# A vision tower on one core: the 192 features split into 128 and 64 instead of 96 and 96

## The chip, the cores and the metric

The kernel runs on one core of a Trainium2 chip, in one launch. The metric is device time in microseconds, from the program's start to its end. A core has five engines that each run their own queue in order: TensorE (PE in the profile, with its weight loads as PEld), VectorE (DVE), ScalarE (ACT), GpSimd (POOL) and SyncE (SP), which here issues most transfers. Everything is in fp32 but one int8 layer, which is computed in bf16. The profile records two matmuls for one fp32 product, and one for a transpose.

## The reference

16 images of 96x96x3 become 37 tokens each (36 patches and a class token) of 192 features. With LN the layer norm without gain, four blocks follow:

```python
h = tok(x, W, class_emb, pos_emb)            # patches @ W, + positions
h = h + linear_attention(LN(h))              # "A": elu+1, kv = k^T v
h = h + lora_attention(LN(h))                # "B": softmax; qkv has 8 low-rank experts, 2 of them gated
h = h + qk_norm_attention(LN(h))             # "C": q, k normed, softmax over the queries; + LN(h)
h = h + slim_block(LN(h))                    # "D", "D2": attention and MLP; second 8 images mix 3 widths
h = h + poly_attention(LN(h))                # "E": relu(1 + s + s^2/2), rows normed
h = h + int8_linear(LN(h))                   # "F"
h = h + norm(x + attention(x)), x = LN(h)    # "G", "G2": softmax, post norm
h = h + routed_experts(LN(h))                # "H": 8 experts of 768, best 2 of each token
```

Every attention has 12 heads of 16 features. q, k and v come from one matrix of 192x576 and, but in G, a projection of 192x192 follows.

## The kernel before, in words

The 16 images are two halves q = 0, 1 of 8 images, and a half is 4 pairs. A pair lies on 101 partitions: image one on rows 0 to 36, image two on rows 64 to 100 (GAP = 64). h, xn, x2 and yt hold tokens on partitions. nT, oT and qT hold features on partitions in two tiles of 96 features; nT and oT have a row of ones as 97th, by which a bias, packed as 97th row of the weights, enters each product.

The work of a half is cut into phases, written by all engines from one list, SCHEDULE, which the string ORDER interleaves by hand: each engine does its part of the phases in this order, and no engine goes ahead of it. An attention layer of a half has these phases. T: TensorE transposes xn into two banks, ScalarE and VectorE copy them to nT, and in layers B, C, D, E and G copy each image's 37 columns three times over into nrep (888 columns). F: key and query products of 296 columns (feature_job); the keys are copied once per head with a mask (kblk), 6 times by ScalarE for tile 0 and in one operation by VectorE for tile 1. S: per image and tile a product of the queries with 6 heads' masked keys, 222 columns; then maxima, subtraction (VectorE) and exponential (ScalarE), pair by pair. W: values, computed per image on 111 rows (3 heads times 37 keys) with nrep as stationary operand, and masked into vblk by VectorE. X: the scores are transposed, 4 groups of 3 heads per pair, and copied to et. O: et against vblk, 4 groups per image, 51 columns with the sum of the row as 17th column of each head; VectorE divides. Z: transposes to oT. P: projection; VectorE adds to h and takes the statistics of the next norm. GpSimd computes the root (its power), ScalarE normalises to xn, and the next layer's T of this half can go.

C has instead of F the phases K (rows of q and k), R (normed and transposed) and N (column softmax). B has G (gate and down product), H (gates transposed and spread over the low-rank rows). D2 has U and V, its two MLP products with 12 hidden tiles' worth of banks f1 and the mixing of hidden values on VectorE. H has G (gate) and C (places of tokens in the experts' slots).

PSUM banks are given to jobs in turn (job_order); start_job waits until the bank's last user was read. keep_busy puts products of the identity in front of phases in which TensorE waited (IDLE_T, IDLE_R, IDLE_O); their numbers are fixed. After the tower the routed experts run in 17 tiles of 128 slots with their own loop (turn_x, fc1, fc2), gathered and added by indirect transfers. fc1 there splits the 192 features into 128 and 64, and holds the 64 on both partition halves.

## Time and profile before

| what | us |
|---|---|
| median of 3 runs | 560.99 |
| lowest, highest | 554.48, 569.63 |
| the profiled execution | 554.48 |
| its span in the trace | 552.4 |

The profiled execution is the lowest of the three. The span is from the first to the last instruction; what the time has more lies around it. TensorE's mean granted clock was 0.942 of full speed (1.0 is 2.4 GHz, 0.5 is 1.2 GHz). Start times in the rows count from the start of the span.

### The profile page before, as it was taken

The page shows a single profiled execution, that of the slowest core. Times are in us where ns is not written, and L with a number is a line of the kernel's source. Part 1 is how long each engine was busy: PE and PEld are TensorE (multiplying, and loading weights), DVE is VectorE, ACT ScalarE, POOL GpSimd, SP SyncE. Part 2 cuts the span into 40 slices and gives each one's busy share as a digit, 9 for nine tenths or more (in the row PEclk, how much of TensorE's full clock was granted, in tenths as well). Part 3 has the DMA queues.
Part 4 walks back from the last instruction along what each step waited for, and adds up shares of the span by engine and source line. Part 5 has one row for each costly group of instructions (what it writes and reads, how often), then busy time and mean ns, then how long its engine had stood idle before and what let it go on. Part 6 is the DMA issues. An engine that isn't in the chain of part 4 may idle for free.

```text
span 552.4 us, 9585 instructions
## 1 busy us (share of the span) xinstructions
PE 473.7 (86%) x3742; PEld 403.3 (73%) x3742; DVE 280.8 (51%) x759; ACT 181.5 (33%) x439; POOL 108.8 (20%) x150
## 2 busy tenths in 40 slices
PE   4899898989898899999999998999878899787850
PEld 4866765987687778787757787689768799776750
DVE  5567735645476487473535576668675422112200
ACT  0222433222431553534545513553220133232220
POOL 3140100002021202010200024200121623334432
PEclk9989979999899999999999999799877799899995
DMA  8900000000030000000003200002000259978722
GB/s 331 258 11 1 1 1 1 2 1 1 1 83 2 2 1 1 2 1 1 0 2 103 70 1 0 2 2 87 18 18 0 78 160 294 261 201 235 212 22 52
DMA packets 18798, 34.78 MB, mean 63 GB/s; under 512 B 2181, under 2 KB 12477, under 8 KB 18544
## 3 DMA queue, kind: packets, MB, share of 16 engines
q1 hardware_dynamic: 15346, 30.19, 18.4%
q0 software_dynamic: 3264, 3.34, 3.6%
q8 instruction: 30, 0.49, 0.4%
q10 hardware_dynamic: 144, 0.64, 0.3%
q14 instruction: 14, 0.11, 0.1%
HBM read 31.49 MB, written 3.13 MB: 63 GB/s over the span
## 4 chain that ended last, share of the span: by engine, by line
PE 49%; DVE 19%; DMA 14%; ACT 7%; issue 6%; POOL 3%; POOLq 1%; SPq 0%; DVEq 0%; ACTq 0%
DMA rows_out<-arena_k,slot_row 8%; PE bank L1302 6%; PE bank L1322 6%; PE bank L1592 5%; PE bank L1498 4%; DMA rows_out<-arena_k,tile_row 4%; PE bank L1544 3%; PE bank L1371 3%; ACT xn L618 3%; PE bank L1280 3%; PE bank L1311 3%; PE bank L1559 3%; DVE stats L793 2%; PE bank L1427 2%; PE bank L1343 2%
## 5 line engine op out<-in xcount | busy, mean ns | idle before, releaser
L499 POOL TENSOR_TENSOR rstd<-rstd_tmp,minus_half 101x4 f32<-101x4 f32 x20 | 20.5, 1025 | 308.3 <-DVE rstd_tmp L803 308.3
L1322 PE MATMUL bank<-weights,rep 96*111 96x192 f32 (+1 forms) x320 | 56.8, 327 | 0.0
L1322 PEld LDWEIGHTS bank<-weights,rep 96*111 96x111 f32 (+1 forms) x320 | 52.1, 175 | 2.2 <-issue 2.1
L1274 PE MATMUL bank<-constants 128*128 128x128 f32 x380 | 49.3, 290 | 0.0
L1274 PEld LDWEIGHTS bank<-constants 128*128 128x128 f32 x380 | 47.5, 205 | 1.0 <-issue 0.2
L1302 PE MATMUL bank<-nT,weights 96*96 96x296 f32 (+1 forms) x144 | 44.0, 454 | 3.8 <-DVE nT L818 2.5
L618 ACT ACTIVATE xn<-h,minus_mean_rstd,rstd 101x192 f32<-101x192 f32 x64 | 29.6, 535 | 46.1 <-POOL minus_mean_rstd L506 46.1
L1302 PEld LDWEIGHTS bank<-nT,weights 96*96 96x96 f32 (+1 forms) x144 | 25.2, 180 | 18.1 <-issue 8.4
L1498 PE MATMUL bank<-arena_k,qT 96*64 96x222 f32 (+1 forms) x320 | 34.1, 367 | 2.4 <-ACT qT L699 1.9
L840 DVE TENSOR_TENSOR vblk<-bank,constants 111x384 f32<-111x384 f32 x40 | 21.6, 554 | 23.8 <-PE bank L1322 15.7
L1498 PEld LDWEIGHTS bank<-arena_k,qT 96*64 96x64 f32 (+1 forms) x320 | 23.2, 129 | 11.0 <-issue 3.9
L1592 PE MATMUL bank<-weights,oT 96*101 96x192 f32 (+1 forms) x144 | 25.4, 328 | 4.7 <-ACT oT L682 4.7
L1343 PE MATMUL bank<-arena_k,weights 128*128 128x128 f32 (+1 forms) x288 | 28.6, 282 | 0.8 <-DVE arena_k L1228 0.8
L1343 PEld LDWEIGHTS bank<-arena_k,weights 128*128 128x128 f32 (+1 forms) x288 | 26.0, 189 | 2.7 <-DVE arena_k L1228 1.3
L765 ACT ACTIVATE rep<-bank,expert_b 128x128 f32<-128x128 f32 x54 | 14.9, 376 | 39.4 <-PE bank L1343 39.4
L1592 PEld LDWEIGHTS bank<-weights,oT 96*101 96x101 f32 (+1 forms) x144 | 23.0, 166 | 6.4 <-ACT oT L682 5.6
L831 DVE TENSOR_TENSOR arena_k<-bank,constants 96x1776 f32<-96x1776 f32 x8 | 16.0, 2003 | 22.4 <-PE bank L1302 13.5
L1358 PE MATMUL bank<-weights,rep 128*128 128x192 f32 x144 | 26.3, 334 | 0.0
L656 ACT ACTIVATE arena_k<-bank,constants 96x296 f32<-96x296 f32 x48 | 19.9, 506 | 16.2 <-PE bank L1302 9.4
L1358 PEld LDWEIGHTS bank<-weights,rep 128*128 128x128 f32 x144 | 23.1, 190 | 1.3
L1371 PE MATMUL bank<-tok_w,arena_k 128*101 128x192 f32 x96 | 17.2, 345 | 7.9 <-DMA arena_k<-in_patches 7.9
L706 ACT ACTIVATE arena_e<-arena_e 101x444 f32<-101x444 f32 x24 | 13.8, 573 | 30.6 <-DVE arena_e L848 30.6
(260 smaller groups left out, 860.5 us busy)
## 6 DMA issues: line engine op xcount, KB each, us to landing
weights<-in_w SPq DMA_DIRECT2D x12, 576.0 KB
weights<-in_w SPq DMA_DIRECT2D x12, 384.0 KB
arena_k<-in_w SPq DMA_DIRECT2D x5, 576.0 KB
arena_k<-in_patches SPq DMA_DIRECT2D x4, 606.0 KB, 8.0
weights<-in_w SPq DMA_DIRECT2D x24, 96.0 KB
arena_k<-in_w SPq DMA_DIRECT2D x5, 384.0 KB
weights<-in_wpack SPq DMA_DIRECT2D x2, 576.0 KB
weights<-in_wpack SPq DMA_DIRECT2D x1, 1152.0 KB
```

Source lines behind the costliest of these rows:

```text
L499: link(g.tensor_tensor(rstd[0:ROWS, a], rtmp[0:ROWS, a], mhalf[0:ROWS, a], ALU.pow))
L618: ins = sc.activation(dst, src, ACT.Identity, scale=rstd[0:ROWS, r:r + 1], bias=nmr[0:ROWS, r:r + 1])
L656: ins = sc.activation(kblk[q][0][:, :, x], src, ACT.Copy, scale=mask[:, x:x + 1])
L840: v.tensor_tensor(vblk[:, 2 * p:2 * p + 2].rearrange("p i g r e -> p (i g) r e")[:, :, :, 0:HD], src, m, ALU.mult).then_inc(*freed(j))
L1274: mm(PS[b][:, 0:128], ident, ident, start=True, stop=True)
L1302: last = mm(o, w(seg, k, col + 96 * s, 96), nt(k, q), start=(k == 0), stop=(k == 1 and not lora))
L1322: last = mm(o, nrep[q][k][0:96 + k, im], w(n + "_qkv", k, 2 * D, D), start=(k == 0), stop=(k == 1 and n != "B"))
L1343: return mm(PS[2 * (j % 2) + m % 2][:, TILE * (m // 2):TILE * (m // 2) + TILE], w1b[j % WSETS][r, k, 128 * m:128 * m + 128], xT[j % 2][r, ...
L1358: last = mm(PS[4 + j % 2][:, 0:D], hT[j % 2][:, m], w2b[j % WSETS][:, m], start=(m == 0), stop=(m == MT - 1))
L1371: last = mm(ps[0:ROWS, D * i:D * i + D], patch[q][:, 2 * c - P8 * q + i, k], tokw[:, k], start=(k == 0), stop=(k == PATCH_K - 1))
L1498: last = mm(ps[GAP * i:GAP * i + m, HH * TOK * s:HH * TOK * s + HH * TOK], qT[s][:, TOK * im:TOK * im + m], kblk[q][s][:, im % Q8].rearran ...
L1592: last = mm(ps[0:ROWS, D * i:D * i + D], pair_cols(oT, k, 2 * c + i), wp, start=(k == 0), stop=(k == 1))
```

## The change

Features are split 128 and 64 (FA, FB). The 128 fill a tile. The 64 of a half's first 4 images lie on partitions 0 to 63 and those of its last 4 images on 64 to 127 of the same columns (nT1, oT1, qT1, kblk1), so that products of 64 rows of different images stand in different halves of the array, and they are issued in turn, each to its own bank. Weights are laid out so as well: the 128 rows once, the 64 rows twice. The same halves are used for output columns.

- F: one pair of banks for keys and queries, products of 148 columns (query_key). Banks are evacuated one by VectorE, one by ScalarE.
- Keys are masked for 4 heads at a time (mask4); scores are products of 64 rows with 148 columns into a quadrant, and lie by 4 heads in 4 banks (score_place), not by pairs. Softmax goes bank by bank, so the first pair's transposes wait for the third bank.
- W: values are computed once per pair on 101 rows (rows_job); two banks instead of four, each read by four operations into the two diagonal parts of vblk. nrep, adrep and their copies go.
- X: groups of 2 heads, scores stored 64 apart, transposed against the matrix packing, which closes the gap between them; 6 per pair for 4. O: 6 groups of 34 columns.
- Biases leave the products: the 97th rows go. Projection biases are added by GpSimd to h (in D to xn) behind the normalisation; values', keys' and queries' biases are added when a bank is read; gate logits get theirs on VectorE (logits_of).
- D2's U and V: 3 hidden tiles per bank and 4 images; V by the halves, and for the mixed half by four groups of 32 output columns in turn.
- Weights are loaded by segment, four transfers each; load_small adds 35 small ones (feature parameters, wide biases over 128 partitions, bias columns, mixing masks). A's vblk is zeroed by GpSimd at the start, whose columns of ones VectorE sets in bias_columns.
- ORDER, the keep_busy numbers, the patch product and the experts' loop stay.

```diff
@@ TensorE @@
+            def rows_job(q, jobs, t0, t1, w0, w1, n, lora=None):
+                per = P8 // len(jobs)
+                banks = [start_job(j) for j in jobs]
+                out = [banks[p // per][0:ROWS, n * (p % per):n * (p % per) + n] for p in range(P8)]
+                for p in range(P8):
+                    mm(out[p], pair0(t0, P8 * q + p), w0, start=(p % per == 0), stop=False)
...
+                for p in (0, 2, 1, 3):
+                    last = mm(out[p], pair1(t1, P8 * q + p), w1(p // 2), start=False, stop=(p % per == per - 1))
+                    if p % per == per - 1:
+                        end_job(jobs[p // per], last)
+            def query_key(n, q):
...
+                whole = [[ps[f][:, QH * x:QH * x + QH] for f in range(2)] for x in range(2)]
+                part = [[ps[x][low(f), 2 * QH:3 * QH] for f in range(2)] for x in range(2)]
+                for f in range(2):
+                    for x in range(2):
+                        mm(whole[x][f], w(seg, D * x, FA), half0(q, f), start=(x == 0), stop=False)
+                for x, a in ((0, D + FA), (1, FA)):
+                    for f in range(2):
+                        mm(part[x][f], w(seg, a, FB), half0(q, f), start=False, stop=False)
...
+                for x in range(2):
+                    for f in range(2):
+                        mm(whole[x][f], w_low(seg, f, D * x, FA), half1(q, f), start=False, stop=False)
+                mm(part[0][0], w_low(seg, 0, D + FA, FB), half1(q, 0), start=False, stop=True)
+                mm(part[1][1], w_low(seg, 1, FA, FB), half1(q, 1), start=False, stop=True)
+                end_job(jobs[1], mm(part[1][0], w_low(seg, 0, FA, FB), half1(q, 0), start=False, stop=True))
+                end_job(jobs[0], mm(part[0][1], w_low(seg, 1, D + FA, FB), half1(q, 1), start=False, stop=True))
@@ S @@
+                    def score(p, heads, i):
+                        x, at = score_place(p, heads)
+                        im, m = 2 * p + i, GAP if i == 0 else TOK
+                        if heads == 2:
+                            f, c = p // 2, im % QI
+                            query, keys = qT1[low(f), q, TOK * c:TOK * c + m], kblk1[q][low(f), c]
+                        else:
+                            query, keys = qT0[low(heads), TOK * (Q8 * q + im):TOK * (Q8 * q + im) + m], kblk0[q][low(heads), im]
+                        last[x] = mm(ps[x][GAP * i:GAP * i + m, HB * TOK * at:HB * TOK * at + HB * TOK], query,
+                                     keys.rearrange("p h k -> p (h k)"), start=True, stop=True)
@@ X @@
-                        for g in range(NG):
-                            last = nc.tensor.transpose(ps[0:GR, 128 * g:128 * g + ROWS], ar[0:ROWS, p, GR * g:GR * g + GR], ident[0:ROWS, 0:ROWS])
+                        for g in range(G2):
+                            x, at = score_place(p, g // 2)
+                            a = GAP * (HB * at + GH * (g % 2))
+                            last = nc.tensor.transpose(ps[0:ROWS, GH * TOK * g:GH * TOK * g + ROWS], ar[0:ROWS, q, x, a:a + ROWS], packing[0:ROWS])
@@ VectorE @@
+            def values(n, q, f):
...
+                for i in range(2):
+                    r = slice(GAP * i, GAP * i + TOK)
+                    src = bank(j)[r, 0:2 * D].rearrange("p (c g y e) -> p c g y e", c=2, y=GH, e=HD)
+                    for y in range(GH):
+                        dst = vblk[GAP * y:GAP * y + TOK, im + i:im + QI:2, :, (HD + 1) * y:(HD + 1) * y + HD]
+                        if bias is None:
+                            ins = v.tensor_copy(dst, src[:, :, :, y])
+                        else:
+                            b = bias[r].rearrange("p (g y e) -> p g y e", y=GH, e=HD)[:, :, y].unsqueeze(1).broadcast_to([TOK, 2, G2, HD])
+                            ins = v.tensor_tensor(dst, src[:, :, :, y], b, ALU.add)
@@ GpSimd @@
+            g.memset(vblk[:], 0.0).then_inc(cleared, 1)
...
+                if ph == "T" and n in "ABE":
...
+                    pool.wait_ge(*xn_ready.at((n, q)))
+                    add_rows(n, q, h[0:ROWS, a], per_row(wide_of(n)))
@@ SyncE @@
+            def load_seg(group, name):
...
+                sp.dma_start(wt[0:HALF, a:a + n], wpack[0:HALF, d:d + n]).then_inc(loaded[group], 16)
+                sp.dma_start(wt[HALF:FA, a:a + n], wpack[0:FA - HALF, d + n:d + 2 * n]).then_inc(loaded[group], 16)
+                for f in range(2):
+                    sp.dma_start(wt[FB * f:FB * f + k, a + n:a + 2 * n], wpack[FA - HALF:HALF, d + n:d + 2 * n]).then_inc(loaded[group], 16)
```

## Rows read from the trace of the kernel before

**Rows 1.** Busy table of the page: us, share of the span, instructions

```profile
PE 473.7 (86%) x3742; PEld 403.3 (73%) x3742; DVE 280.8 (51%) x759; ACT 181.5 (33%) x439; POOL 108.8 (20%) x150
```

**Rows 2.** Windows: us; busy (records) of PE, PEld, DVE, ACT, POOL; PEclk, DMA share, GB/s

```profile
25.00:128.00 103.00, 93.09 (x674) 73.70 (x673) 61.23 (x163) 29.88 (x69) 12.72 (x19) 0.95 0.03 8
128.00:243.00 115.00, 104.71 (x938) 88.89 (x937) 72.19 (x182) 45.42 (x100) 12.65 (x19) 0.99 0.05 11
243.00:330.00 87.00, 83.13 (x642) 64.75 (x640) 44.38 (x115) 39.62 (x81) 11.73 (x13) 1.00 0.10 28
330.00:437.00 107.00, 91.78 (x741) 82.42 (x742) 71.22 (x208) 34.39 (x73) 22.96 (x27) 0.87 0.08 20
392.00:437.00 45.00, 35.65 (x241) 33.42 (x242) 27.01 (x96) 7.81 (x17) 11.23 (x14) 0.78 0.09 20
437.00:552.40 115.40, 83.85 (x659) 76.70 (x657) 19.45 (x68) 29.07 (x111) 42.78 (x48) 0.90 0.66 178
```

**Rows 3.** Chain of waits in order of time: start us, us, what

```profile
146.31 4.90 PE bank L1498 x32
151.21 2.80 PE bank L1592 x16
...
157.40 1.87 ACT xn L618 x4
159.31 0.91 PE bank L1280 x8
...
182.72 2.87 PE bank L1592 x16
...
194.41 0.91 PE bank L1280 x8
...
208.93 2.84 PE bank L1592 x16
...
217.79 0.63 DVE arena_e L848
...
222.35 0.90 PE bank L1280 x8
...
411.57 5.24 PE bank L1427 x24
```

**Rows 4.** Timeline, TensorE, layer E: start, us, line, tiles, records

```profile
290.58 4.23 PE L1302 MATMUL bank<-nT,weights 96*96 96x296 f32 x16 [0.76 <-DVE nT L818]
...
296.06 3.22 PE L1498 MATMUL bank<-arena_k,qT 96*64 96x222 f32 x32 [0.54 <-DVE arena_k L831]
299.21 5.48 PE L1322 MATMUL bank<-weights,rep 96*111 96x192 f32 x32
...
305.22 1.72 PE L1514 MATMUL bank<-constants,arena_e 101*111 101x101 f32 x16
...
310.90 2.07 PE L1531 MATMUL bank<-vblk,et 111*64 111x51 f32 x64
...
317.45 2.83 PE L1592 MATMUL bank<-weights,oT 96*101 96x192 f32 x16 [0.60 <-ACT oT L682]
```

**Rows 5.** Groups by form, an expert tile, 485.2 to 487.5 us: busy, mean ns

```profile
L1343 PE MATMUL bank<-arena_k,weights 128*128 128x128 f32 x12 | 1.5, 275 | 0.0
L1343 PE MATMUL bank<-arena_k,weights 64*128 64x128 f32 x12 | 0.9, 289 | 0.0
```

**Rows 6.** Groups by form, VectorE: busy us, mean ns, idle before

```profile
L840 DVE TENSOR_TENSOR vblk<-bank,constants 111x384 f32<-111x384 f32 x40 | 21.6, 554 | 23.8 <-PE bank L1322 15.7 <-PE bank L1324 8.1
...
L847 DVE TENSOR_REDUCE score_max<-bank 101x12 f32<-101x444 f32 x24 | 14.7, 611 | 2.7 <-PE bank L1498 2.7
...
L1056 DVE COPY arena_e<-bank 101x192 f32<-101x192 f32 x8 | 2.9, 356 | 2.2 <-ACT x_y L678 2.2
```

**Rows 7.** Timeline of the first 66 us: SyncE issues and GpSimd

```profile
6.12 0.49 SPq L410 DMA_DIRECT2D weights<-in_wpack  x1
...
31.21 0.67 POOL L528 TENSOR_SCALAR constants<-constants,parameters 97x384 f32<-97x384 f32 x1 [2.70 <-DMA weights<-in_wpack]
```

1154 lines of the change are left out of this document (677 added, 477 removed).

## The prediction

> **What bounds the kernel now.** I read the busy table first: TensorE is busy 86% of the span, VectorE 51% [rows 1]. Then the span by stage: from 25 to 437 us lies the tower of layers, whose four stretches hold 93.1, 104.7, 83.1 and 91.8 us of TensorE work, 373 us in 412; the routed experts after 437 us (115.4 us) and the patch product before 25 us are not touched in their products [rows 2]. Last the chain of waits. It runs on TensorE nearly everywhere, but at each layer norm it leaves it: after the projection of a half it goes over statistics, GpSimd's root and ScalarE's normalisation to the transposes of that half's next layer. In layer C that took from 154.0 (151.21 + 2.80) to 159.31 us, 5.3 us, just as long as the one value phase that TensorE had in hand meanwhile. In front of D, with two norms, it took from 185.6 to 194.41, 8.8 us; for D's second half, where ScalarE also has four exponentials to do before it, from 211.8 to 222.35, 10.6 us [rows 3]. So TensorE is the bound, and the second bound is right behind it: a faster TensorE arrives at these handovers early and waits.
>
> **The change, part by part.** A record is half an fp32 product, so counts below are halves of the profile's. Durations are of one phase of one half (8 images) [rows 4].
>
> Scores: 16 products of 222 columns took 3.22 us, two column groups at a time. Now 24 of 148, as many columns, over four quadrants. No row shows four at once; bounds are 3.2 (no gain) and 1.6 (twice as fast). I take 1.7, since both kinds of pairing are in the trace: columns here, rows in the experts, where 12 records with 64 rows, alternating between partition halves, took 0.9 us against 1.5 for 12 with 128 rows, a factor of 1.6 [rows 5]. Gain 1.5, ten times: 15 us.
>
> Values: 16 products of 192 columns, 5.48 us, 0.34 each. Now 4 with 128 rows and 4 with 64 in pairs: 1.36 + 1.36/1.6 = 2.2. Gain 3.2, ten times: 32 us. B's low-rank term had 8 more and gets 4: 1.3 more, twice: 3 us. This part needs no pairing to be true: unpaired it is 2.7.
>
> Query and key: 8 of 296 columns, 4.23 us, so 0.26 for half the width. Now 4 whole, 4 in two column groups, 4 in two row groups, 4 in quadrants: 1.05 + 0.55 + 0.65 + 0.35 = 2.6. Gain 1.6, eight times (B's with its low-rank term 2): 14 us.
>
> Projections: 8 of 192, 2.83 us; now 4 + 4/1.6 of 0.35, 2.3. Gain 0.5, ten times: 5 us. By the same factor the wide row products of A and C gain 1 us four times, A's small ones 2 twice, D2's two MLP products about 8 together (its four 32-column groups I count as a factor of 3, bounds 1 and 4), the gates about 5, most of it in H, whose 24 records took 5.24 us at the low clock and become 16 [rows 3]: 21 us.
>
> Against that: the packing transposes are 24 instead of 16: 1.72 becomes 2.5, 8 us over ten. The products with the values are 48 of 34 columns instead of 32 of 51. They took 2.07 us for 64 records, 32 ns each; if the floor is by record, 96 take 3.1, if it is by column, 2.07. I take the first: 10 us over ten. The Trainium skill (TensorEngine Tiling (Array Packing), Instruction Overhead) says the same in a rule that speaks against this split: a product of few columns costs as much as one of 60, and a factor should not be taken from a dimension that is already small. By it this part costs those 10 us, by the columns nothing.
>
> Sum on TensorE: 15 + 32 + 3 + 14 + 5 + 21 - 18 = 72 us of 373.
>
> Other engines. One activation and one copy of 888 columns per layer half, which repeated nT, go. Values: four 384-column operations of 0.554 us become eight of 192, whose like (the copy in A) is 0.356: 2.8 for 2.2 us. Score maxima and subtraction keep their shape, 0.611 each reduction, but the transposed bank now holds 444 columns for 296, so at 1.03 ns a column (0.554 less 0.356 us over 192) each of the 16 wide operations of C's column softmax costs 0.15 us more [rows 6]: 2.4 us a half, on the path, since the product with the values waits for the last: +5 us. The key blocks fall from 1776 columns on VectorE to 1184 and are shared in a like way by ScalarE: by the same slope 0.6 us less, which I leave out, because in B and G the added bias breaks them into eight short operations. A's wide products now finish all banks at their end instead of one after another, so that VectorE's key and value work, some 1.1 us a pair, starts later; and VectorE has bias_columns (nine small operations) in its queue between A's masks and its output, with A's first output waiting behind. I walk A at +3 us, which eats its TensorE gain (bounds: -4, all of that gain, and +6). GpSimd adds the bias rows to h behind each normalisation, where nothing is late; its clearing of vblk, score padding and ad comes before its first root, which waits for the patch product anyway. SyncE issues some 70 more transfers at 0.35 to 0.5 us each [rows 7], 30 us; most of it hidden behind the patch product. Before, GpSimd's mix_small had D's weights, the last it needs, at 31.21 us; now they come after some 80 issues from about 4 us on, so at 33 plus their flight, near 37. mix_small waits for them and holds A's bias addition and B's root behind it; by my walk A's first projection ends near 53, so this is covered (uncovered, 1 us for each of lateness).
>
> **What of the 72 us reaches the end.** I walked the phases in their written order with the new lengths, letting each T start no earlier than its handover allows. How far ahead of before I find it: first output of layer A and B's second query phase, 0 (B's gating chain on VectorE and the two-step expansion bound it, and the biased key blocks, eight short operations for one long, 0.8 more); C's first transposes, 8; C's second half, 11, of which 2 because the scores at 146.31 ran at the low clock, 4.90 for 3.2 us [rows 3]. Here it stops: P to T takes 5.3, and the value phase is now 2.2. D's first half: scores and values before it now take 3.9 for 8.8, and T keeps its 8.8: 12. D's second half: T keeps 10.6: 11. D2 begins 11 ahead, ends 19 ahead (no handover is bound there). E: 22 at its second half, 25 at F. G: 30 at its end, VectorE with its scores, values and norms being the one that is late. H's gates: 34. So 38 of 72 us turn into waits on norms and VectorE. From the 34 I take 5 for the column softmax, which the walk left at its old length, and 9 for the clock: some six new waits of 3 to 5 us, each followed by work at the low clock; the row of the scores at 146.31 shows what that costs, 1.7 us (1.5 by six). Left: 20 us.
>
> The profiled execution took 554.48 us (552.4 of span, 2.1 around it). 554.5 - 20 = 534.5. It was the fastest of three; the median shown is 6.5 above it. I forecast 541 for the median.
>
> **The rivals.**
> (a) The handovers cost less: the walk without the clock and with half of the lost waits filled by the other half's work. 34 + 19 - 5 = 48 us, median 513. For it: VectorE has half its time free. Against it: the order is written out, and no engine may pull the later phase forward.
> (b) Pairing does not come about (64-row tiles in the same bank, or every switch between whole and halved array costs a pause). Then values and B's term leave 29 us, X and O cost 18, and 7 go in A and C: 4 us gained or less: median 557, no change. For it: no row shows quadrants, and none shows often-switched forms. Against it: rows 5.
> (c) Slower: the clock. After 392 us, where TensorE was 79% busy, it was granted 0.78, and 0.87 over the last 107 us of the tower, against 0.95 to 1.00 in the tower before [rows 2]. With 72 us less work in a tower 34 us shorter TensorE is busy 301 of 378 us, 80%. If all of it runs like the stretch after 392 us, at 0.78, 44% of 378 us is at 1.2 GHz instead of 10% of 412: 125 us more, 80% of it work, half of which is lost: 50 us. 34 - 5 - 50 = -21: median 582. It decides once a further 58 us of TensorE's time run at 1.2 GHz, half of which is lost, as much as the 29 gained. For it: the gaps are many. Against it: the stretch after 392 is full of tiny products and one long serial chain, while the tower's gaps are short and bursts long; the stretch from 128 to 243 us, with gaps of 2 us in C, still had 0.99. The Trainium skill (TensorE: Matmul & The Clock Gate, Loop structure matters more than you think) puts the same danger as a matter of where waits stand between bursts; by that rule, the trace agrees at 146.31, where the slow scores follow a wait.
>
> **How the numbers follow.** What a measurement of this kernel can tell from no change is about 2%, 11 us. My forecast (525 to 552): 0.50. (a): 0.15. (b) and mixtures near no change: 0.19. (c): 0.12; something else with a loss 0.02, with a gain 0.02. Faster than 549.8: most of the forecast (0.47), (a) and the rest, 0.65; within 2%: 0.22; slower: 0.13. The range for 8 in 10 takes in half of (a), and (b) and its upward mixtures: 508 to 567.
>
> **What would show it.** Value phases of 2.2 us, scores of 1.7, query and key 2.6, products with the values 3.1: each right or wrong by itself. TensorE's busy time near 405 us plus what the clock adds. New idle in front of the transposes of C's, D's and E's halves, released by ScalarE's normalisation. The patch product and the routed experts as long as before. Wrong would make me: scores at 3.2 (no quadrants); a clock under 0.85 in the tower; GpSimd late with B's first root; or VectorE so full in B and G that S to O grows.

## The result, and the profile after

Changed kernel: median 581.6 us of 12 runs (577.04 to 586.64); kernel before, on the same chips, 564.66 (554.48 to 570.6). Ratio 1.0426, 95% interval 1.0372 to 1.0481: slower by 17 us between the medians and by some 24 us by the ratio, where 541 had been forecast. The kernel before varies by 3% from run to run, the slower ones at a lower granted clock, so ratios here and below are of undisturbed runs alone (within 1.5% of a kernel's fastest), while medians and ranges are of all. The profiled execution took 581.42 us, 579.5 of it span, at a mean granted clock of 0.851 (before 0.942).

The busy row answers to [rows 1]: TensorE's busy time fell by only 12 us, from 86 to 80% of a longer span; GpSimd rose by 23 us; VectorE did not move.

```profile
PE 461.6 (80%) x4398; PEld 400.9 (69%) x4398; DVE 282.3 (49%) x858; ACT 167.1 (29%) x445; POOL 132.2 (23%) x168
```

Next the windows, columns as in [rows 2]. I cut the span at the same events in both kernels: 25 us, then the first transposes of B's, C's, E's and H's first half, then the first transposes of the experts. The changed kernel:

```profile
25.00:70.45 45.45, 32.96 (x227) 21.30 (x224) 25.40 (x100) 8.82 (x27) 13.94 (x18) 0.72 0.37 96
70.45:143.03 72.58, 58.19 (x535) 48.21 (x531) 38.67 (x116) 17.33 (x40) 4.75 (x6) 0.82 0.01 1
143.03:315.02 171.99, 141.78 (x1559) 122.27 (x1559) 92.17 (x251) 65.93 (x164) 30.37 (x35) 0.88 0.04 10
315.02:426.74 111.72, 92.56 (x1105) 82.21 (x1101) 73.21 (x213) 35.68 (x83) 19.72 (x22) 0.83 0.11 35
426.74:469.30 42.56, 34.97 (x238) 33.16 (x237) 25.30 (x90) 7.09 (x15) 11.96 (x14) 0.74 0.11 28
469.30:579.50 110.20, 83.06 (x647) 75.92 (x646) 19.35 (x68) 29.01 (x111) 40.75 (x47) 0.90 0.67 181
...
25.00:469.30 444.30, 360.45 (x3652) 307.14 (x3649) 254.76 (x769) 134.85 (x329) 80.73 (x94) 0.83 0.09 25
```

The kernel before, cut at the same events:

```profile
25.00:58.19 33.19, 29.68 (x218) 20.63 (x216) 24.30 (x77) 9.18 (x23) 7.90 (x13) 0.95 0.10 23
58.19:127.50 69.31, 62.91 (x451) 52.57 (x452) 36.59 (x86) 20.71 (x46) 4.82 (x6) 0.95 0.00 1
127.50:288.93 161.43, 149.38 (x1208) 121.06 (x1206) 92.55 (x236) 67.48 (x144) 20.14 (x27) 0.99 0.03 8
288.93:392.77 103.84, 95.10 (x878) 82.08 (x877) 69.30 (x173) 44.85 (x95) 15.98 (x18) 0.97 0.12 35
...
25.00:439.40 414.40, 375.12 (x3001) 312.15 (x3000) 249.02 (x665) 149.31 (x323) 61.97 (x80) 0.95 0.07 18
```

The last rows of the two fences give the account of the tower. Busy time multiplied by the clock is, as an estimate, the work at full speed: 375.1 x 0.95 = 356 us before, 360.5 x 0.83 = 299 after, 57 less. What the low clock adds is the rest of the busy time, 19 us before and 61 after: 42 more. Idle is 39.3 before, 83.9 after: 45 more. -57 + 42 + 45 = +30, and the experts took 2.8 less. (The clock has two digits here, so 57 and 42 are good to some 4 us, and the profiled execution of the kernel before is its fastest, which makes the difference larger than that of the medians.) Layer A lost 12.3 us, C to D2 10.6, E to G 7.9, B 3.3; H's stretch gained 4.

The lengths of the phases at full clock, layer E, against [rows 4]:

```profile
316.49 1.25 PE L1540 MATMUL bank<-nT,weights 128*128 128x148 f32 x8 [0.56 <-ACT nT L761]
317.67 0.72 PE L1543 MATMUL bank<-nT,weights 128*64 128x148 f32 x8
...
321.55 1.73 PE L1761 MATMUL bank<-key_blocks,qT 64*64 64x148 f32 x48 [0.87 <-DVE key_blocks L965]
323.21 1.55 PE L1522 MATMUL bank<-weights,nT 128*101 128x192 f32 x8
324.69 0.90 PE L1527 MATMUL bank<-weights,nT 64*101 64x192 f32 x8
327.81 0.82 PE L1484 MATMUL bank<-constants,xn 101*128 101x101 f32 x4 [2.22 <-ACT xn L740]
...
335.46 2.99 PE L1813 MATMUL bank<-vblk,et 101*64 101x34 f32 x96
```

Scores took 1.73 us, values 2.4 (from 323.21 to 325.59), products with the values 2.99. Query and key end at 319.68, where the next phase starts: 3.2. And this is what the same engine did where it had waited, in C, D and E:

```profile
173.88 0.57 PE L1484 MATMUL bank<-constants,xn 101*128 101x101 f32 x4 [4.18 <-ACT xn L740]
...
187.46 4.83 PE L1813 MATMUL bank<-vblk,et 101*64 101x34 f32 x96 [1.98 <-DVE et L1040]
...
213.63 0.94 PE L1484 MATMUL bank<-constants,x_y 101*128 101x101 f32 x4 [6.04 <-ACT x_y L746]
...
227.64 4.20 PE L1813 MATMUL bank<-vblk,et 101*64 101x34 f32 x96 [1.95 <-DVE et L1040]
...
232.48 0.91 PE L1484 MATMUL bank<-constants,x_y 101*128 101x101 f32 x4 [0.64 <-issue]
...
234.51 2.85 PE L1522 MATMUL bank<-weights,oT 128*101 128x192 f32 x8 [0.45 <-issue]
...
250.67 0.94 PE L1484 MATMUL bank<-constants,x_y 101*128 101x101 f32 x4 [5.66 <-ACT x_y L746]
...
352.55 5.30 PE L1813 MATMUL bank<-vblk,et 101*64 101x34 f32 x96 [1.15 <-DVE et L1048]
```

The long waits stand where the forecast put them, at the transposes behind a norm. In these rows the products with the values, 2.99 us at full clock, take 4.20 to 5.30 behind waits of 1.15 to 1.98 us, and behind the wait of 1.95 us three groups in a row are slow: 4.20, then 0.91 for 0.57, then 2.85 for 1.54.

Layer A lost 12.3 us before any of these waits. First TensorE, then VectorE, then GpSimd:

```profile
51.23 4.63 PE L1522 MATMUL bank<-weights,nT 128*101 128x384 f32 x8
...
67.83 2.05 PE L1665 MATMUL bank<-key_blocks,qT 128*64 128x136 f32 x16 [4.64 <-DVE key_blocks L1260]
...
60.27 1.31 DVE L1248 TENSOR_SCALAR x_y<-x_y 101x192 f32<-101x192 f32 x1
...
61.89 0.55 DVE L1054 TENSOR_TENSOR h<-bank,h 101x384 f32<-101x384 f32 x1
...
64.79 2.67 DVE L1260 TENSOR_TENSOR key_blocks<-bank,mask 128x272 f32<-128x272 f32 x8
...
52.95 0.59 POOL L639 TENSOR_SCALAR mix_masks<-mix_masks,parameters 128x192 f32<-128x192 f32 x1 [23.20 <-DMA weights<-in_wpack]
```

These 384-column products end at 57.3 us with all four banks at once. VectorE works them off until 61.9, then does the first half's residual and statistics, and only then the masks (64.79) that A's second output waits for. GpSimd had D's weights at 52.95, not near 37.

The products themselves ran at the low clock: 4.63 us, where the same ones took 2.83 in the trace of experiment 1, whose edit leaves layer A as it is:

```profile
49.44 2.83 PE L1523 MATMUL bank<-weights,nT 128*101 128x384 f32 x8
...
63.22 2.04 PE L1666 MATMUL bank<-key_blocks,qT 128*64 128x136 f32 x16 [4.70 <-DVE key_blocks L1261]
...
65.85 0.93 PE L1485 MATMUL bank<-constants,xn 101*128 101x101 f32 x4
```

There A's second output and B's first transposes come 4.6 us earlier (63.22 and 65.85 for 67.83 and 70.45); in experiment 17, also unedited here, they come at 68.09 and 70.72. So some 4.6 of the 12.3 us come with the clock of the single execution, and an edit in A that moves these times by less in one trace is not shown to have done it. The lead is not kept either: C's first transposes come at 144.80 in experiment 1 and at 143.03 here.

### The profile page after: what moved, and what is told of

The parts are those of the page before. It is cut to its first block, busy times and chain, and to the rows that moved or that the text cites. A ratio compares the mean times of both kernels' runs of the same rounds, so it can differ in the third digit from the quotient of the medians.

```text
span 579.5 us, 11216 instructions
## 1 busy us (share of the span) xinstructions
PE 461.6 (80%) x4398; PEld 400.9 (69%) x4398; DVE 282.3 (49%) x858; ACT 167.1 (29%) x445; POOL 132.2 (23%) x168
## 4 chain that ended last, share of the span: by engine, by line
PE 46%; DVE 25%; DMA 12%; ACT 7%; issue 6%; POOL 3%; POOLq 1%; SPq 0%; DVEq 0%; ACTq 0%
DMA rows_out<-et,slot_row 7%; PE bank L1522 5%; PE bank L1813 5%; DMA rows_out<-et,tile_row 3%; PE bank L1604 3%; PE bank L1475 3%; DVE stats L938 3%; ACT xn L740 3%; PE bank L1484 3%; DVE scores L1014 3%; PE bank L1825 2%; DVE score_max L1013 2%; PE bank L1527 2%; PE bank L1796 2%; PE bank L1576 2%
## 5 line engine op out<-in xcount | busy, mean ns | idle before, releaser
L1475 PE MATMUL bank<-constants 128*128 128x128 f32 x380 | 55.5, 312 | 0.0
L1813 PE MATMUL bank<-vblk,et 101*64 101x34 f32 (+1 forms) x960 | 37.5, 239 | 9.5 <-ACT et L868 4.4
L1813 PEld LDWEIGHTS bank<-vblk,et 101*64 101x64 f32 (+1 forms) x960 | 36.4, 146 | 11.7 <-issue 10.9
L1796 PE MATMUL bank<-packing,scores 101*101 101x101 f32 x240 | 32.2, 307 | 1.5 <-DVE vblk L1002 1.5
L1796 PEld LDWEIGHTS bank<-packing,scores 101*101 101x101 f32 x240 | 31.0, 222 | 3.0 <-issue 3.0
L1576 PE MATMUL bank<-et,weights 128*128 128x128 f32 (+1 forms) x288 | 31.5, 298 | 0.8 <-DVE et L1428 0.8
L1522 PE MATMUL bank<-weights,nT 128*101 128x192 f32 (+2 forms) x128 | 31.4, 388 | 0.0
L1576 PEld LDWEIGHTS bank<-et,weights 128*128 128x128 f32 (+1 forms) x288 | 28.8, 204 | 3.0 <-DVE et L1428 1.3
L1522 PEld LDWEIGHTS bank<-weights,nT 128*101 128x101 f32 x128 | 20.5, 182 | 8.8 <-issue 8.8
L1591 PE MATMUL bank<-weights,oT 128*128 128x192 f32 x144 | 26.3, 334 | 0.0
L1591 PEld LDWEIGHTS bank<-weights,oT 128*128 128x128 f32 x144 | 23.1, 190 | 1.3
```

Source lines behind the costliest of these rows:

```text
L1475: mm(PS[b][:, 0:128], ident, ident, start=True, stop=True)
L1522: mm(out[p], pair0(t0, P8 * q + p), w0, start=(p % per == 0), stop=False)
L1576: return mm(PS[2 * (j % 2) + m % 2][:, TILE * (m // 2):TILE * (m // 2) + TILE], w1b[j % WSETS][r, k, 128 * m:128 * m + 128], xT[j % 2][r, ...
L1591: last = mm(PS[4 + j % 2][:, 0:D], hT[j % 2][:, m], w2b[j % WSETS][:, m], start=(m == 0), stop=(m == MT - 1))
L1796: last = nc.tensor.transpose(ps[0:ROWS, GH * TOK * g:GH * TOK * g + ROWS], ar[0:ROWS, q, x, a:a + ROWS], packing[0:ROWS])
L1813: last = mm(ps[GAP * pr:GAP * pr + m, VW * i + gw * g:VW * i + gw * (g + 1)], et[0:ROWS, q, g, at:at + m], vblk[0:ROWS, im, g], start=True ...
```

## The experiments

A time is the median of a run's executions, with the range behind it. The runs come from six sessions, in which the medians of the kernel before lay between 565.2 and 569.1 us, so a difference of 3 us between runs of different sessions tells nothing.

After the comparison my theory was that the clock takes back most of what the shorter products free, with lost cover at the norms as what starts it; the rival was that the handovers alone set the end and the clock only stretches what would be idle anyway.

**1. More filler products (e1).** The kernel has filler products (keep_busy: products of the identity whose results nobody reads) ahead of some waits. This run has more of them and no other edit:

```
-IDLE_T = {("B", 1): 11, ("D", 1): 8, ("F", 1): 25, ("G", 1): 9, ("H", 0): 10, ("H", 1): 12}
+IDLE_T = {("B", 1): 16, ("C", 0): 16, ("C", 1): 25, ("D", 0): 36, ("D", 1): 38, ("D2", 0): 16, ("D2", 1): 9, ("E", 1): 13,
+          ("F", 0): 11, ("F", 1): 25, ("G", 1): 18, ("H", 0): 10, ("H", 1): 30}
...
-IDLE_O = {("B", 0): 12, ("C", 0): 12, ("C", 1): 15, ("G", 1): 14}
+IDLE_O = {("B", 0): 12, ("C", 0): 12, ("C", 1): 24, ("D", 1): 11, ("E", 1): 6, ("G", 1): 26}
```

> The changed kernel with more filler products ahead of the waits in which its TensorE stands idle (the first transposes of both halves of C, D and D2, of second halves of B, E, G and H and first half of F, and four weighted sums), some 160 more products in all, each about as long as its share of the wait (0.12 us at full clock). Nothing else differs. Theory clock (the shortened and idle TensorE lost its clock, and the clock costs most of the loss): the mean granted clock rises from 0.85 towards 0.93, TensorE's own products shorten by some 25 us and the end comes 10 to 20 us earlier than the changed kernel's 581.6. Theory handovers (the chain residual, statistics, root, normalisation sets the end, and the clock only eats what would be idle): the clock rises too, but the time falls by less than 5 us, because what the products gain goes into the waits.

568.8 us (565.3 to 570.6), before 566.6 in the same session; clock 0.903. 13 us were gained by work of no use. The diff adds 226 products and not the expected 160, and each took some 0.2 us and not 0.12 (832 filler records in 102.6 us for 380 in 55.5). H's first transposes came 13.6 us earlier; E's were 3.5 us ahead, so F's and G's part moved most.

**2. GpSimd's operations for D later (e2).**

```
-                if (n, ph, q) == ("A", "F", 0):
+                if (n, ph, q) == ("B", "F", 1):
                     mix_small()
```

> The changed kernel with GpSimd's ten operations on D's projection weights moved from its queue's place in layer A, where they stood 23.2 us waiting for D's weights to land at 52.95, to after the second half of B's low-rank product. Nothing else differs. If GpSimd's place costs A its late end (B's first transposes at 70.45 against 58.19 before): B's first transposes come 2 to 5 us earlier, VectorE's 1.31 us minimum at 60.27 goes back to 0.25 us, and the time falls by 2 to 5 us. If the burst of key-and-value banks that end together is the cause: B's first transposes move by less than 1 us and the time by less than 2 us.

The minimum was back at 0.25 us and B's first transposes came at 68.74, 1.7 us earlier. That is less than the 4.6 us by which unedited traces differ there, though beside experiment 17's trace, whose wide products took 3.74 us as they did here (3.75), it is 2.0. The time was 582.7 (575.3 to 584.5). No gain at the end is shown.

**3. A's key-and-value banks in two batches (e3).** Products of pairs 0 and 2 to their end, then of 1 and 3.

```
+                if per == 1:
+                    for pair in ((0, 2), (1, 3)):
+                        for p in pair:
+                            mm(out[p], pair0(t0, P8 * q + p), w0, start=True, stop=False)
+                        for p in pair:
+                            end_job(jobs[p], mm(out[p], pair1(t1, P8 * q + p), w1(p // 2), start=False, stop=True))
+                    return
```

> The changed kernel with A's key-and-value products of each half in two batches of two image pairs instead of one of four, so that two banks are ready about 3 us before the others. Same products, same count. If the banks that end together cost A its late end: A's second weighted sum starts 2 to 4 us earlier than 67.83 and the time falls by 2 to 5 us. If ScalarE and VectorE, which read the banks in the order 0, 1, 2, 3 while they now come as 0, 2, 1, 3, gain only the first bank: 1 to 1.5 us. If something else (GpSimd's queue) holds A: less than 1 us.

578.4 (574.7 to 580.5). A's second output began at 66.29, 1.5 us earlier. That is the second case by its number, but it too is less than unedited traces differ by, and the 3 us at the end are no more than sessions differ by.

**4. The kernel before with half its value products (e4).**

```
-                    for k in range(2):
-                        last = mm(o, nrep[q][k][0:96 + k, im], w(n + "_qkv", k, 2 * D, D), start=(k == 0), stop=(k == 1 and n != "B"))
+                    for k in range(1, 2):
+                        last = mm(o, nrep[q][k][0:96 + k, im], w(n + "_qkv", k, 2 * D, D), start=True, stop=(n != "B"))
```

> The kernel before with one of the two products of each value column left out (the one over the first 96 features; a part of the computation is missing), so that TensorE's value phases of 5.4 us take about 2.8 us in ten halves, some 26 us less, and no other engine does anything else. Theory handovers: the time falls by only 5 to 12 us of the 26, the rest appears as waits for VectorE and for the normalised rows. Theory clock alone: the time stays within 5 us because the clock falls. Theory of my prediction (28 % of TensorE's saving reaches the end): about 7 us less, 557. If TensorE's length were the bound: 25 us less, 540.

557.4 (554.5 to 560.2) against 566.6 (553.9 to 569.9): 9 of 26 us between the medians. The lowest runs of the two are alike, so 9 is the most that can be claimed, and no gain at all is not excluded. The busy row of this run, and its group of value products:

```profile
PE 474.1 (85%) x3582; PEld 399.9 (72%) x3582; DVE 280.1 (50%) x759; ACT 182.0 (33%) x439; POOL 108.7 (20%) x150
```

```profile
L1322 PE MATMUL bank<-weights,rep 97*111 97x192 f32 x160 | 30.6, 330 | 0.0
```

The value products took 30.6 us instead of 56.8, and yet TensorE was busy for 474.1 us as in [rows 1]: at a granted clock of 0.894 (before 0.942) the others got longer by as much. So the kernel before, too, turns at most a third of a TensorE saving into time.

**5 and 6. Another order (e5), and with fillers (e6).** Six exchanges in the written order, among them D's transposed scores ahead of the transposes that had waited 6.04 us.

```
-ORDER = ("0100001010110110101011001000010101010101001010011011011100101001101101010101100100101010011011011010100101010110010111")
+ORDER = ("0100001001110110101011001000010101011001001010011101011100011001101101010101100100011010011011011010010101010110010111")
```

> The changed kernel with the order of the phases of the two halves changed in six places, nothing else: A's first projection is put ahead of the second half's query, key and value products, C's scores of the first half go behind B's second projection, and in D, D, E and G one more phase (transposed scores or scores) of the other half stands ahead of first transposes that waited for ScalarE (6.04, 5.66, 2.22 and 1.79 us). Theory handovers (phases got shorter than the chain behind them, so that the old order covers it no more): 8 to 16 us less than the changed kernel's 581.6, and the six waits fall to under half. Theory clock alone: under 5 us less, since the idle time only moves and the clock stays at 0.85.

586.5 (586.2 to 589.6), ratio 1.038 (1.023 to 1.052) where the unchanged order had 1.043 (1.037 to 1.048): neither better nor worse that can be told, and none of the 8 to 16 us. ScalarE's queue before D's first transposes, and TensorE:

```profile
212.29 0.57 ACT L859 ACTIVATE et<-et 101x444 f32<-101x444 f32 x1 [0.73 <-DVE et L1029]
212.78 1.84 ACT L740 ACTIVATE xn<-h,minus_mean_rstd,rstd 101x192 f32<-101x192 f32 x4
214.65 1.49 ACT L746 ACTIVATE x_y<-xn,rstd_second 101x192 f32<-101x192 f32 x4
...
216.19 0.93 PE L1484 MATMUL bank<-constants,x_y 101*128 101x101 f32 x4 [9.94 <-ACT x_y L746]
```

A phase moved forward on TensorE moves its evacuations forward on the other engines. Here ScalarE had four exponentials of C to do, each waiting for VectorE, before it might normalise D: the wait grew from 6.04 to 9.94. At G's first transposes the tower was 3.3 us ahead (370.74 for 374.01), and at those of G's second half 4.8 behind (392.12 for 387.34). H's first transposes came at 427.67 for 426.74, as before. B's at 67.08 show no gain of A's exchange, since the unedited trace of experiment 1 has them at 65.85.

> The same new order with the filler products of the first experiment of this study. If order and clock are two separate losses that add up: 581.6 less 8 to 16 for the order, less 8 to 13 for the clock, 553 to 565, below the kernel before. If they are the same loss seen twice (fillers only stand where the order leaves idle time): no better than the better of the two alone, 568; the fillers, now too many where the waits have gone, can then even cost 3 to 5 us.

585.4 (580.2 to 590.2) at clock 0.898, some 14 us more than the old order with the same fillers (568.8, after the sessions' 569.1 and 566.6 for the kernel before are set off) and outside both cases. The trace shows fillers in the way of what no longer waited: ahead of the transposes of D's second half they ended at 257.99, and the rows had been ready since 252.77; at three other first transposes they were some 3 us too long.

**7. The kernel before without its tower's fillers (e7).** IDLE_T and IDLE_O empty, IDLE_R zero.

> The kernel before without its tower's filler products (166 of them, some 20 us of TensorE time), nothing else. Theory clock: the granted clock falls from 0.94 to 0.86 to 0.90 and the time rises by 8 to 15 us, which would show that the fillers of the kernel before were sized for its own idle times and that losing their effect is worth what the change lost. If the clock does not matter: within 3 us, since every filler stands in idle time.

575.7 (565.6 to 582.3) against 569.1, ratio 1.011 (1.003 to 1.019), which is 6 us. The clock was 0.873 to 0.879 in the runs that the ratio takes, against 0.916 to 0.931 in those of the kernel before. The direction is right, the size is less than I expected. The fillers left out are worth more than the 20 us of the expectation: 49.3 us of filler records fell to 10.0.

**8. Neighbours on the same partitions (e8).**

```
-                for p in (0, 2, 1, 3):
+                for p in (0, 1, 2, 3):
                     last = mm(out[p], pair1(t1, P8 * q + p), w1(p // 2), start=False, stop=(p % per == per - 1))
```

> The changed kernel with the 64-row products of values, projections, C's rows, A's and the gates issued in the order of image pairs 0, 1, 2, 3 instead of 0, 2, 1, 3, so that two neighbours stand on the same 64 partitions and do not run beside each other. Same products. The 64-row part of a phase goes from 0.90 to about 1.55 us, some 15 us more of TensorE time in all. If TensorE's length set the end: 12 to 15 us slower, 594 to 597. Theory handovers and clock: within 4 us of 581.6, since the longer phases fill waits and lift the clock.

584.6 (580.2 to 588.6), but the edit did not do what I meant. Layer E's values:

```profile
331.07 1.54 PE L1522 MATMUL bank<-weights,nT 128*101 128x192 f32 x8
332.55 0.91 PE L1527 MATMUL bank<-weights,nT 64*101 64x192 f32 x8
```

The 64-row part stayed at 0.9 us, so the run is a second measurement of the changed kernel, in another session. It tells nothing of TensorE's length, only that two and two in a row overlap as well as alternating ones.

**9. Fillers at the remaining waits (e9).** The fillers of 1, and more ahead of A's two outputs, between B's two small products and ahead of G's second scores.

```
                 if (n, ph) == ("A", "O"):
+                    keep_busy(("o", n, cs[0]), 26 * q + 10)
...
                     end_job(("dT", q), last)
+                    keep_busy(("dx", q), 16 * q + 2)
...
                 if ph == "S":
+                    if (n, q) == ("G", 1):
+                        keep_busy(("s", n, q, 0), 14)
```

> The first experiment's kernel (filler products at the waits of C to H) with filler products at the waits that it left: ahead of A's two weighted sums (10 and 36), between B's two small products (2 and 18) and ahead of G's second scores (14), since the granted clock there stayed at 0.72 to 0.78 from 58 to 143 us. Theory clock: the windows of A and B go to 0.9 or more and the end comes another 4 to 8 us earlier than the first experiment's 568.8. If that stretch is bound by the handovers alone: the clock rises there but the time stays within 2 us.

560.8 (553.7 to 561.7) against 566.8, ratio 0.988 (0.977 to 0.998). The window of this kernel's tower up to the experts, and its timeline ahead of E's second transposes:

```profile
25.00:448.00 423.00, 386.99 (x4271) 339.97 (x4270) 254.10 (x769) 134.77 (x329) 80.90 (x94) 0.94 0.10 27
```

```profile
316.37 3.17 PE L1476 MATMUL bank<-constants 128*128 128x128 f32 x26
319.37 0.51 PE L1485 MATMUL bank<-constants,xn 101*128 101x101 f32 x4
```

Clock 0.94 for 0.83, the tower 21 us shorter, nothing else changed. In the whole kernel 992 filler records took 125.5 us, for 380 in 55.5. The low clock now adds 387.0 - 387.0 x 0.94 = 23 us instead of 61.

**10. GpSimd's additions cut to 8 columns (e10).** Most of the bias rows is left out.

```
-                g.tensor_tensor(dst, dst, src, ALU.add).then_inc(*h_plus.inc((n, q)))
+                g.tensor_tensor(dst[:, :, 0:8], dst[:, :, 0:8], src[:, :, 0:8], ALU.add).then_inc(*h_plus.inc((n, q)))
```

> The changed kernel with GpSimd's additions of a bias row to the rows of the residual (and to D's) cut from 192 columns to 8, so that each takes some 0.2 instead of 1.8 us; most of the bias is left out of the computation. Nothing else differs. If GpSimd's added work slows VectorE beside it or holds a residual update: 3 to 8 us less than 581.6, with VectorE's busy time down by 2 us or more. If it stands where nothing is late, as the prediction had it: within 2 us.

578.7 (578.4 to 584.3): 3 us between the medians, the lower edge of the first case, with VectorE busy 279.6 for 282.3. The ratio to the kernel before, 1.027 (1.017 to 1.037) for 1.043, would allow some 9 us. GpSimd's work costs little, and how much is not settled.

**11, 12 and 13. Repairs and fillers together (e11, e12, e13).** A's projection ahead of its second query, key and value products, two batches, GpSimd later; with the fillers of 9, of 1, and of 9 with A's last cut from 36 to 10.

> Filler products of the ninth run, A's first projection ahead of the second half's query, key and value products, A's key-and-value products in two batches, and GpSimd's operations for D moved to B. Theory: the small losses in A (2 to 5 us) and the clock (13 to 20 us) are separate and add up: 556 to 564, level with the kernel before or just below. Rival: the gain in A is given back later, since B's waits are for engines that the earlier start does not help: 566 to 570.

569.2 (562.8 to 574.6) for run 11, near its rival.

> As the eleventh run, but with the first experiment's filler products only. Against that run it tells what the fillers of A and B are worth: by the clock theory 4 to 8 us slower than it; against the first experiment it tells what A's order, the two batches and GpSimd's place are worth together, 2 to 5 us by the theory that the losses add up, none by its rival.

568.7 (565.2 to 575.3) for run 12, as 1 without the repairs.

```
-                    keep_busy(("o", n, cs[0]), 26 * q + 10)
+                    keep_busy(("o", n, cs[0]), 10)
```

> The eleventh run's kernel with the fillers ahead of A's second weighted sum cut from 36 to 10, because with the first projection moved ahead that wait is 1.97 us and no longer 4.64. If the oversized filler was what made the eleventh run slow: B's first transposes start near 67 instead of 74.4 us and the time is 557 to 562, at or below the ninth run's 560.8. If one of the repairs itself harms later stages: 566 or more, as in the eleventh and twelfth runs.

561.7 (559.2 to 571.0) for run 13, as 9. So the repairs are worth nothing at the end (rival of 11), and the 8 us of run 11 were one group of 36 fillers too many. It stood in front of an output that in run 5, in the same order, had started at 64.45:

```profile
62.64 10.40 PE L1476 MATMUL bank<-constants 128*128 128x128 f32 x72
72.98 1.14 PE L1674 MATMUL bank<-key_blocks,qT 128*64 128x136 f32 x16
```

**14. The kernel before with more fillers (e14).** Some 60 more at its own waits (IDLE_T, IDLE_O, IDLE_R, IDLE_SLOT and IDLE_ROWS raised; the first is shown).

```
-IDLE_T = {("B", 1): 11, ("D", 1): 8, ("F", 1): 25, ("G", 1): 9, ("H", 0): 10, ("H", 1): 12}
+IDLE_T = {("B", 1): 13, ("D2", 0): 8, ("D", 1): 8, ("F", 1): 30, ("G", 1): 11, ("H", 0): 18, ("H", 1): 22}
```

> The kernel before with some 45 more filler products at its own waits (first transposes of H 8 and 10, of D2 8, weighted sum of D 4, slots 6, the rest 2 to 5 each). If the kernel before has the same remedy open to it, it gains 4 to 8 us on its 566, and the changed kernel with fillers is no better than it. If its waits are too short for fillers to matter, as its trace has it (the longest in the tower 2.5 us against 6.0): within 3 us.

562.5 (557.0 to 570.2) against 569.1, medians 7 us apart; by ratio 0.995 (0.989 to 1.002) it is not told from no change. Its median is within 2 us of those of runs 9 and 13: with fillers in both kernels (clock 0.936 and 0.935 in their profiles) the change is worth nothing that can be told, either way.

**15. Runs 8 and 9 together (e15).**

> The ninth run's kernel (clock held by fillers) with the 64-row products issued so that neighbours share their 64 partitions, as in the eighth run. If TensorE's length counts once the clock is held: 5 to 15 us slower than 560.8. If the handovers set the tower's length: within 3 us, as the phases only eat into the fillers' room.

562.9 (559.4 to 570.6). Void for the question like run 8, but a second measurement of run 9.

**16 and 17. The values' 128-row products issued twice, with and without fillers (e16, e17).**

```
+                if jobs[0][0] == "v":
+                    for p in range(P8):
+                        mm(out[p], pair0(t0, P8 * q + p), w0, start=True, stop=True)
```

> The ninth run's kernel (clock held by fillers) with the 128-row products of the values issued twice in all ten halves, some 15 us more TensorE work at full clock; every other engine does the same as before. If TensorE's length counts once the clock is held: 10 to 15 us slower than 560.8, 571 to 576. If the chain through VectorE, GpSimd and ScalarE sets the tower's length: under 5 us slower.

578.1 (573.4 to 580.1), 17 us more than 560.8.

> The changed kernel as it is, with the same doubled products and no more fillers. Theory clock and handovers: the added work stands where TensorE waited (behind the values come the first transposes that wait for ScalarE), it lifts the granted clock from 0.85 towards 0.88, and the time does not rise: 576 to 583. If TensorE's length counts: 590 to 597.

581.5 (579.6 to 583.2), clock 0.859: no more than the 581.6 without the added work. Layer E of run 17:

```profile
326.08 1.55 PE L1523 MATMUL bank<-weights,nT 128*101 128x192 f32 x8
327.47 1.46 PE L1525 MATMUL bank<-weights,nT 128*101 128x192 f32 x8
...
330.68 0.56 PE L1484 MATMUL bank<-constants,xn 101*128 101x101 f32 x4 [0.92 <-ACT xn L740]
```

The second pass takes 1.4 us and the wait behind it falls from 2.22 to 0.92. In this kernel 15 us of TensorE work are free. With the waits already full of fillers (run 16) they cost all they take.

**18. Bank by bank (e18).** Each bank's 128-row and 64-row products together, so that the first is ready early; 3 to 5 fillers fewer ahead of the first transposes of seven halves (the expectation says eight).

```
-                for p in range(P8):
-                    mm(out[p], pair0(t0, P8 * q + p), w0, start=(p % per == 0), stop=False)
...
+                for x, j in enumerate(jobs):
+                    mine = range(per * x, per * x + per)
+                    for p in mine:
+                        mm(out[p], pair0(t0, P8 * q + p), w0, start=(p % per == 0), stop=False)
...
+                    for p in mine:
+                        last = mm(out[p], pair1(t1, P8 * q + p), w1(p // 2), start=False, stop=(p % per == per - 1))
+                    end_job(j, last)
```

> The ninth run's kernel with every wide row product (projections, values, layer A's and C's rows, gates) issued bank by bank, so that the first bank is ready half a product earlier, and with 3 to 5 filler products fewer ahead of eight first transposes, as their waits get shorter. Same useful products. If the late start of the chain behind the projections is what eats the saving: each of some 12 handovers shortens by 1.1 us, the value copies on VectorE start 1.2 us earlier, and the time is 546 to 555. If the chain is bound elsewhere (ScalarE's and VectorE's queues, the exponentials): 558 to 563, as the ninth run.

595.3 (588.5 to 600.8), ratio 1.055 (1.045 to 1.064): far outside both cases. The values of one half:

```profile
347.46 0.90 PE L1525 MATMUL bank<-weights,nT 128*101 128x192 f32 x4
348.29 0.89 PE L1530 MATMUL bank<-weights,nT 64*101 64x192 f32 x4
349.11 0.90 PE L1525 MATMUL bank<-weights,nT 128*101 128x192 f32 x4
349.93 0.89 PE L1530 MATMUL bank<-weights,nT 64*101 64x192 f32 x4
```

Alone with its own half of the partitions a 64-row product takes as long as one of 128 rows: four take 1.65 us instead of 0.83. The phase is 3.3 for 2.4 us, and all row products of the kernel together took 128 us for the 78 of run 9; run 16 showed that with the waits full such time reaches the end. The question it was made for, whether the chain starts too late, is not answered by it.

## Why the prediction was wrong

**TensorE's sum** named 72 us; the account gives some 57. Scores (1.7) and products with the values (3.1) were right, values 2.4 for 2.2, query and key 3.2 for 2.6, which is 5 us over eight; the rest of the 15 us is not traced to a phase. A record of 34 columns takes 31 ns (2.99 us for 96), one of 51 took 32: the price is by record, as taken. The Trainium skill (TensorEngine Tiling (Array Packing), Instruction Overhead) has a product of one column as long as one of 60, and the trace agrees for 34 and 51 columns. 15 us less removed did not turn a gain into a loss: run 17 adds as much work and takes no longer.

**The clock term is the first step that failed**: "9 for the clock: some six new waits of 3 to 5 us", with 1.7 us from one row as the price of each. Measured: the low clock added 42 us more to TensorE's work than before, 33 over the term, and fillers alone brought 21 us back at the end. The error was to multiply a count of long waits by the cost of the one phase behind each. Groups behind waits of 1.15 to 1.98 us were slow as well (187.46, 227.64 and 352.55 above), and more than one group behind a wait is slow (227.64 to 237.3 us above): from 143 to 315 us the clock was 0.88 over the whole stretch, where before it had 0.99. The Trainium skill (TensorE: Matmul & The Clock Gate, A second HAM failure mode: psum-queue depth-cycling) describes a kernel that loses speed by frequent short idles between groups of products; the runs here agree, and the prediction had weighed only the long waits. The runs show it as a cause and not as an effect: fillers alone, which do nothing but keep TensorE at work, gave back 13 and then 21 us of the 17 to 24 lost. Not all 42 us were on the path: the fillers of run 9 took 38 of them away (61 to 23) and the end came 21 us earlier.

**Rival (c), the clock, has the sign and the cause of what happened**: it gave 582, the median is 581.6. The agreement in the number is luck (it took the whole tower at 0.78 and kept the walk's 34 us; the tower had 0.83, and the walk failed too), but its condition, 58 us more at 1.2 GHz, can be checked: 0.83 for 0.95 over 444 us is 0.34 x 444 - 0.10 x 414 = 110 us more of the span at the low level, and 42 / 0.5 = 84 us of TensorE's time. What I held against it, that in C the clock had stayed at 0.99 beside waits of 2 us, was read from a kernel with 5.48 us value phases and 3.2 us scores between its waits, not 2.4 and 1.7. That the shorter phases are why the same waits now cost the clock is argued, not shown by a run of its own.

**The walk is the second step, and it weighs at least as much.** It had the changed kernel 34 us ahead at H's gates. With the clock held, run 9 needs 338.7 us from B's to H's first transposes (68.80 to 407.50), the kernel before 334.6 (58.19 to 392.77), at nearly the same clock:

```profile
68.80:407.50 338.70, 312.10 (x3677) 276.68 (x3673) 202.62 (x571) 118.74 (x287) 53.85 (x60) 0.96 0.05 16
...
58.19:392.77 334.58, 307.39 (x2533) 255.70 (x2533) 198.45 (x495) 133.04 (x285) 40.94 (x51) 0.97 0.05 15
```

Without its clock term the forecast would have been 532; run 9 took 560.8. So the walk fails by itself too, and not by the clock. One part of it can be read: with both banks of a projection ending together, the second residual began 1.2 us behind the product's end in C (at 168.62, the end at 167.39), where before it began with it (154.03 and 154.01); the handover took 6.5 us (167.39 to 173.88) for 5.3, D's 10.0 (203.62 to 213.63) for 8.8. I saw this for A's products and not for the projections. That it is what eats the walk's gain is argued, not shown; run 18 missed it. What run 9's fillers themselves cost where they outlast a wait is also in the 338.7: at eight first transposes of this stretch they ran on for 0.1 to 2.4 us after ScalarE had the rows ready, 8.6 us in all (in D from 207.08 to 209.16). Even without that, an estimate, the stretch would be only 4 to 5 us ahead. What holds the rest stays open. The column softmax was as priced: its operations of 467 ns take 621.

**Layer A** I walked at +3, bounds -4 to +6; it was +12.3. Some 4.6 of it are the low clock of the wide products, as the unedited trace of experiment 1 shows. What GpSimd's place, the batches and the order add (1.7, 1.5 and 3.4 us in one trace each) is less than that and not shown. The three repairs together brought nothing at the end (runs 11 to 13). D's weights came at 52.95, not 37: I had some 80 issues done at 33 us, 0.36 us each, and SyncE's 81 from 3.94 to 49.88 us took 0.57 on average; moving GpSimd's wait for them brought nothing at the end (run 2).

**Rival (b)** is refuted: runs 18 and 8 give pairing a factor of 2 in the 64-row products. **Rival (a)** fails on the same walk. **GpSimd's additions** "where nothing is late" was right within some 3 us by the medians (run 10). The experts: 110.2 for 113.0, as said.

## What to carry to other kernels

Where an engine's phases are cut between handovers that stay as long, ask first what the engine does in the time that it gains: here it idled, its clock fell, and the work that was left got dearer by 42 of the 57 us that had been removed. Cut a phase and fill the new gap in the same edit, with fillers sized to the wait that is left, since one group of fillers of 10.4 us in front of a shorter wait cost 8 us. And try beforehand what a saving is worth by leaving out or doubling some products: 26 us less gave 9 at most, 15 us more cost nothing, and the first of these could have been known before the split was written. Before a shift in one trace is put down to an edit, look at how far the unedited stretch varies between traces: here by 4.6 us in layer A.

## What I had not expected of the hardware

Two 64-row products on the two halves of the partitions run in the time of one, also when two on one half are followed by two on the other (0.90 and 0.91 us for eight records in the two orders); a phase that keeps to one half per bank gets none of it (0.89 for four records, as long as four of 128 rows). Four 32-column groups in D2's last product overlap fully: in the changed kernel's timeline four products of 296 columns, one to each group, start every 0.5 us (313.66, 314.15, 314.65), as long as one such product took before (3.20 us for the 12 records of six, at 285.79). And the same useful products in the same order had a granted clock of 0.83 or 0.94 over a tower of 444 or 423 us, with fillers in the waits as the only difference.
